# An eight-row ring in the first adjacency sweep, one-hots built four pairs at a time, and earlier, interleaved loads

### What is the reference?

```python
x = x + _L0_gnn_ref(_layernorm(x), adj, W, b)      # A @ (ln(x) @ W + b) / column sums of A
x = x + _L0_ffn_ref(_layernorm(x)[None], Wg, bg, W1, b1, W2, b2)[0]   # top 2 of 8 experts, gelu, D=256, F=1024
x = x + _L1_gnn_ref(_layernorm(x), adj, WL, bL)    # relu(norm(A + I) @ ln(x) @ WL.T + bL)
x = x + _L1_ffn_ref(_layernorm(x)[None])[0]        # elementwise: argmax of one-hots, shifts, add
```

### Which lines change?

In sweep 0 `xn` becomes a ring of eight rows (`xn_ring`), in space that the sums use later. GpSimd splits all 32 rows before its other work, VectorE makes all five pieces before it centres the weights, and ScalarE casts the rows four ahead of the degree sums, four rows to three tiles. The first eight adjacency tiles are loaded with no wait; the last three pieces of x move from ScalarE's DMA queue to SyncE's, behind adjacency tiles 1, 4 and 6, and the weights behind tile 7. ScalarE runs one square root early. TensorE transposes rows from tile 20, three per tile, instead of from tile 14, two per tile, and the work on W0 moves with it. Loads of x for the next layer are issued after each stored pair. The one-hots are built for four pairs by three VectorE operations, not for one pair by two. In the second block the second slot's transposes go into the first slot's first layer, and VectorE splits one quarter of the hidden values ahead of the second slot's rows.

```diff
--- before.py
+++ after.py
@@ -43,10 +43,10 @@
 LATE_UNIT0 = 28
 LATE_ROWS_UNIT = 24
 MIDDLE_RING = 4
-PSUM_HOTS = 40
 MORE_PAIRS = 2 * MAX_PAIRS
 ROW = D + E
-HOTS = 8
+HOTS = 4
+XN_RING = 8
 
 FLAG = 1.875
 SUM_SCALE = 0.25
@@ -199,6 +199,7 @@
     SUM_AT = w.at
     sum_hi = w("sum_hi", [P, DC, SWEEP], F16)
     sum_lo = w("sum_lo", [P, DC, SWEEP], F16)
+    xn_ring = Region(SUM_AT, w.at)("xn_ring", [P, XN_RING, D], F32)
     SUMS_END = w.at
     stats0 = w("stats0", [P, NT, 6], F32)
     mv0 = w("mv0", [P, NT, 2], F32)
@@ -220,8 +221,8 @@
     rows_early = w("rows_early", [P, 4, 2 * D], F16)
     xn8 = w("xn8", [P, G, D], F32)
     w = Region(SUM_AT, SUMS_END)
-    row_hot = [w(f"row_hot{i}", [P, P], F16) for i in range(HOTS)]
-    blk_hot = [w(f"blk_hot{i}", [P, BLOCKS], F16) for i in range(HOTS)]
+    row_hot = [w(f"row_hot{i}", [P, HOTS, P], F16) for i in range(2)]
+    blk_hot = [w(f"blk_hot{i}", [P, HOTS, BLOCKS], F16) for i in range(2)]
     chosen16 = [w(f"chosen16{k}", [P, NT, E], F16) for k in range(2)]
     mix = w("mix", [P, NT, E], F32)
     running = w("running", [P, NT + 1, E], F32)
@@ -240,6 +241,7 @@
     count_ps = pb[6][:, 0:P]
     past = pb[6][:, P:P + 2 * MAX_PAIRS * E].rearrange("p (s e) -> p s e", e=E)
     lack_ps = pb[5][:, 0:BLOCKS]
+    same_blk = [pb[k][:, 0:HOTS * BLOCKS].rearrange("p (q b) -> p q b", b=BLOCKS) for k in (4, 3)]
     inside = pb[0][:, 0:NT * E].rearrange("p (n e) -> p n e", e=E)
     total = pb[1][:, 0:NT * E].rearrange("p (n e) -> p n e", e=E)
     small = iter(range(0, 512, NT))
@@ -299,8 +301,9 @@
     def over_experts(ap):
         return ap.unsqueeze(2).broadcast_to([P, NT, E])
 
-    XT_FROM, ROWS_OUT_AT, ROWS_OUT_LAST = 14, 4, 20
+    XT_FROM, XT_EACH, ROWS_OUT_AT, ROWS_OUT_LAST = 20, 3, 4, 20
     PIECES = ((0, 2), (2, 6), (8, 8), (16, 8), (24, 8))
+    X_LATER = {1: 2, 4: 3, 6: 4}
 
     with nc.Block() as block:
 
@@ -310,12 +313,19 @@
                 sp.wait_ge(sem("unit_lo"), u + 1)
                 sp.dma_start(unit_f[u % 2][:, :], W1_unit[u]).then_inc(sem(f"unit_loaded{u % 2}"), 16)
 
+            def load_x(g):
+                at, tiles = PIECES[g]
+                sp.dma_start(agg[:, at:at + tiles, :], x_v[:, at:at + tiles, :]).then_inc(sem(f"x_loaded{g}"), 16)
+
             for s in range(NS):
                 for j in range(NT):
-                    sp.wait_ge(sem("adj_used"), s * NT + j + 1)
-                    sp.wait_ge(sem("deg_ready"), s * NT + j + 1)
+                    if s or j >= RING:
+                        sp.wait_ge(sem("adj_used"), s * NT + j + 1)
+                        sp.wait_ge(sem("deg_ready"), s * NT + j + 1)
                     sp.dma_start(adj_f[j % RING][:, :], adj_v[j, :, s * SWEEP:(s + 1) * SWEEP]).then_inc(sem(f"adj_full{j % RING}"), 16)
-                    if (s, j) == (0, 3):
+                    if s == 0 and j in X_LATER:
+                        load_x(X_LATER[j])
+                    if (s, j) == (0, RING - 1):
                         for dst, src in weights:
                             sp.dma_start(dst, src).then_inc(sem("weights_loaded"), 16)
                     if (s, j) in UNIT_AT:
@@ -387,24 +397,22 @@
             pool.iota(spare_i[:, :], [[1, 1]], base=T // 2, channel_multiplier=1).then_inc(sem("numbers_set"), 1)
             pool.iota(slots_i[:, :], [[SLOT, 2 * MAX_PAIRS]], base=0, channel_multiplier=0).then_inc(sem("numbers_set"), 1)
 
-            def split_row(n, i):
+            def split_row(n):
                 pool.wait_ge(sem("hid_hi_ready"), n + 1)
-                pool.tensor_tensor(feat0[:, n, 1, 0:LAST], xn[:, i, 0:LAST], feat0[:, n, 0, 0:LAST], ALU.subtract
+                pool.tensor_tensor(feat0[:, n, 1, 0:LAST], xn_ring[:, n % XN_RING, 0:LAST], feat0[:, n, 0, 0:LAST], ALU.subtract
                                    ).then_inc(sem("hid_lo_ready"), 1)
 
             pool.sem_inc(sem("hid_lo_ready"), 2)
-            for n in range(2 * G):
-                split_row(n, n % 2)
+            for n in range(NT):
+                split_row(n)
             pool.wait_ge(sem("weights_loaded"), 16 * len(weights))
             pool.wait_ge(sem("ones_set"), 6)
             pool.tensor_copy(w0s[:, 0, DC - 1, D:D + 1], ident[:, LAST % P:LAST % P + 1]).then_inc(sem("pick_set"), 1)
+            pool.wait_ge(sem("w0_centred"), 1)
+            pool.dma_start(w_f[LAST % P:LAST % P + 1, 0, DC - 1, :], b0.rearrange("(a n) -> a n", a=1)).then_inc(sem("b0_loaded"), 16)
             pool.wait_ge(sem("zrow_set"), 1)
             pool.dma_start(ln_rows[T:, :], zrow[:, :]).then_inc(sem("spare_zeroed"), 16)
             pool.dma_start(x_rows[T:, :], zrow[:, 0:D]).then_inc(sem("spare_zeroed"), 16)
-            pool.wait_ge(sem("w0_centred"), 1)
-            pool.dma_start(w_f[LAST % P:LAST % P + 1, 0, DC - 1, :], b0.rearrange("(a n) -> a n", a=1)).then_inc(sem("b0_loaded"), 16)
-            for n in range(2 * G, NT):
-                split_row(n, n % 2)
             pool.wait_ge(sem("spare_zeroed"), 32)
 
             def load_x_again(m):
@@ -429,18 +437,11 @@
             pool.wait_ge(sem("w0g_ready"), 2)
             for m in range(G):
                 load_x_again(m)
-            for n in range(G):
+            for n in range(2 * G):
                 low_row(n)
                 if n % 2:
                     store_pair(n - 1)
-            for m in range(G, G + G // 2):
-                load_x_again(m)
-            for n in range(G, 2 * G):
-                low_row(n)
-                if n % 2:
-                    store_pair(n - 1)
-            for m in range(G + G // 2, 2 * G):
-                load_x_again(m)
+                    load_x_again(G + n // 2)
 
             def split_middle(u):
                 pool.wait_ge(sem("middle_hi"), 2 * (u - W2_UNIT0) + 2)
@@ -491,8 +492,9 @@
             def rows(g):
                 at, tiles = PIECES[g]
                 for n in range(at, at + tiles):
-                    v.wait_ge(sem("hid_lo_ready"), n + 1)
-                    v.tensor_scalar(xn[:, n % 2, :], agg[:, n, :], mv0[:, n, 0:1], r[:, n:n + 1], ALU.subtract, ALU.mult
+                    if n >= XN_RING:
+                        v.wait_ge(sem("hid_lo_ready"), n + 1 + 2 - XN_RING)
+                    v.tensor_scalar(xn_ring[:, n % XN_RING, :], agg[:, n, :], mv0[:, n, 0:1], r[:, n:n + 1], ALU.subtract, ALU.mult
                                     ).then_inc(sem("xn_ready"), 1)
 
             def split_unit(u):
@@ -572,21 +574,17 @@
                 for e in range(E):
                     v.memset(rev[:, e:e + 1], float(E - e)).then_inc(sem("numbers_taken"), 1)
 
-            for g in range(3):
+            for g in range(len(PIECES)):
                 row_factors(g)
                 rows(g)
             centre_weights()
-            row_factors(3)
-            rows(3)
-            row_factors(4)
             split_unit(0)
-            rows(4)
-            split_w0()
             split_unit(1)
             for n in range(NT):
                 take_transposed(n)
                 if n == 10:
                     take_w0T()
+                    split_w0()
                 if n == 18:
                     split_unit(2)
             split_w0g()
@@ -750,16 +748,22 @@
                 st.did(v.tensor_copy(row[:, k, :], place_i[k]))
             st.wait()
 
-            for q in range(2 * NT):
-                n, k, i = q // 2, q % 2, q % HOTS
-                if q >= HOTS:
-                    v.wait_ge(sem("inverse_used"), q - HOTS + 1)
-                numbers = count_ps if q < PSUM_HOTS else count16[:, :]
-                v.tensor_scalar(row_hot[i][:, :], numbers, row[:, k, n:n + 1], None, ALU.is_equal
+            def over_pairs(numbers):
+                return numbers.unsqueeze(1).broadcast_to([P, HOTS, numbers.shape[1]])
+
+            def over_columns(values, n, columns):
+                return values[:, n:n + HOTS].unsqueeze(2).broadcast_to([P, HOTS, columns])
+
+            BATCHES = 2 * NT // HOTS
+            for q in range(BATCHES):
+                k, n, i = q // (NT // HOTS), q % (NT // HOTS) * HOTS, q % 2
+                if q >= 2:
+                    v.wait_ge(sem("inverse_used"), (q - 1) * HOTS)
+                v.tensor_tensor(row_hot[i][:, :, :], over_pairs(count_ps), over_columns(row[:, k, :], n, P), ALU.is_equal
                                 ).then_inc(sem("hot_ready"), 1)
-                v.tensor_scalar(blk_hot[i][:, :], numbers[:, 0:BLOCKS], blk[:, k, n:n + 1], val[:, n:n + 1],
-                                ALU.is_equal, ALU.mult).then_inc(sem("hot_ready"), 1)
-                if q == 4 * HOTS:
+                st.link(v.tensor_tensor(same_blk[i], over_pairs(count_ps[:, 0:BLOCKS]), over_columns(blk[:, k, :], n, BLOCKS), ALU.is_equal))
+                v.tensor_tensor(blk_hot[i][:, :, :], same_blk[i], over_columns(val, n, BLOCKS), ALU.mult).then_inc(sem("hot_ready"), 1)
+                if q == BATCHES // 2:
                     v.wait_ge(sem("exp_ready"), 1)
```

(68 more changed lines are left out.)

### What did one profiled run look like?

The page is one execution under the profiler, slowest core; times in us unless marked ns, Lnnn a source line. Parts: engine busy times, 40 slices in busy tenths (PEclk is TensorE's granted clock), DMA queues, the critical chain, the costliest instruction groups (busy, mean ns, idle before and its releaser), DMA issues. The chain is left out here.

```text
span 1104.5 us, 22260 instructions
## 1 busy us (share of the span) xinstructions
PE 969.2 (88%) x6724; PEld 630.4 (57%) x6725; DVE 569.1 (52%) x1723; ACT 406.5 (37%) x826; POOL 357.2 (32%) x416
## 2 busy tenths in 40 slices
PE   4649999999943499999999999999918999999993
PEld 1225444444521278989898989989813444444541
DVE  5633411216579765656566665656516525160754
ACT  3483666758678232323333232323202201010111
POOL 3310000012456424545454545455425320020110
PEclk9879999999975599999999999999968999999997
DMA  9556889899798322323232323232339987876770
GB/s 350 200 189 217 268 298 327 297 334 362 279 314 267 114 57 46 53 43 53 43 54 43 56 42 57 42 54 43 54 62 382 409 294 269 309 238 195 231 264 33
DMA packets 91266, 200.01 MB, mean 181 GB/s; under 512 B 13328, under 2 KB 47120, under 8 KB 91088
## 3 DMA queue, kind: packets, MB, share of 16 engines
q1 hardware_dynamic: 69248, 164.17, 43.0%
q0 software_dynamic: 17792, 31.02, 14.5%
q10 hardware_dynamic: 4176, 4.19, 1.1%
HBM read 176.41 MB, written 22.94 MB: 180 GB/s over the span
## 5 line engine op out<-in xcount | busy, mean ns | idle before, releaser
L927 PE MATMUL bank<-adj_f,feat 128*128 128x512 f16 x1024 | 245.0, 394 | 22.9 <-DMA adj_f<-in_adjT 22.9
L1206 ACT ACTIVATE act_f<-bank,b_sb 128x256 f32<-128x256 f32 x304 | 127.6, 471 | 291.5 <-PE bank L1151 291.5
L1151 PE MATMUL bank<-rT,experts 128*128 128x256 f16 x1824 | 208.3, 275 | 3.5 <-DVE rT L1219 3.5
L1172 PE MATMUL bank<-experts,act_h 128*128 x1824 | 205.3, 273 | 1.4 <-DVE y_f L1251 1.4
L1151 PEld LDWEIGHTS bank<-rT,experts 128*128 x1824 | 179.8, 99 | 26.0 <-issue 4.0
L1172 PEld LDWEIGHTS bank<-experts,act_h 128*128 128x128 f16 x1824 | 176.9, 98 | 21.5 <-issue 1.7
L1069 POOL DMA_INDIRECT x_rows<-y,token x76 | 121.8, 1603 | 194.2 <-DVE y L1258 166.3
L927 PEld LDWEIGHTS bank<-adj_f,feat 128*128 128x128 f16 x1024 | 97.8, 97 | 151.4 <-issue 21.4
L1591 PE MATMUL bank<-adj_g,feat 128*128 128x512 f16 x768 | 179.6, 387 | 0.0
L809 ACT ACTIVATE spent<-adj_f 128x1024 f16<-128x1024 f32 x128 | 135.1, 1055 | 40.8 <-DMA adj_f<-in_adjT 35.0
L1591 PEld LDWEIGHTS bank<-adj_g,feat 128*128 128x128 f16 x768 | 73.8, 96 | 93.7 <-issue 0.3
(11 more groups left out here) (259 smaller groups left out, 937.0 us busy)
## 6 DMA issues: line engine op xcount, KB each, us to landing
adj_f<-in_adjT SPq DMA_DIRECT2D x128, 512.0 KB, 6.2
adj_g<-in_adjT SPq DMA_DIRECT2D x72, 512.0 KB, 5.9
adj_early<-in_adjT SPq DMA_DIRECT2D x24, 512.0 KB, 6.8
adj_g<-in_adjT SPq DMA_DIRECT2D x48, 256.0 KB, 3.2
unit_f<-in_W SPq DMA_DIRECT2D x16, 512.0 KB, 7.5
stage<-in_W SPq DMA_DIRECT2D x12, 512.0 KB, 7.3
x_ring<-in_x POOLq DMA_DIRECT2D x16, 256.0 KB, 7.5
x_rows<-agg SPq DMA_DIRECT2D x4, 1024.0 KB, 10.4
```

The source lines that it names most:

```text
L927: last = pe.matmul(mine(s)[ib * DC + c][:, :], feat0[:, j, h, c * P:(c + 1) * P], adj_0[j % RING][:, ib * HALF_SWEEP:(ib + 1) * HALF_SWEEP ...
L1151: last = pe.matmul(pb[2 + q][:, k * SLOT:(k + 1) * SLOT], w1_part(e * DC + (f // FQ * W2_UNIT0 + c), wh)[:, (f % FQ) * P:(f % FQ + 1) * P] ...
L1172: last = pe.matmul(pb[6 + r][:, 0:D], act_h[i][:, ah, f, r * P:(r + 1) * P], experts[:, ds(e * DC + (W2_UNIT0 + f // UH), 1), wh, (f % UH) ...
L1206: last = a.activation(act_f[q][:, k, :], pb[2 + q][:, k * SLOT:(k + 1) * SLOT], ACT.Gelu, bias=b1_sb[:, ds(e * FC + (2 * q + k), 1)], scal ...
```

### What were the times without the change?

| what | us |
|---|---|
| median of three runs (1108.24 to 1108.98) | 1108.67 |
| profiled execution, its own time | 1106.47 |
| its span | 1104.5 |
| TensorE matmul busy | 969.2 (88%) |
| VectorE busy | 569.1 (52%) |
| ScalarE busy | 406.5 (37%) |
| GpSimd busy | 357.2 (32%) |
| mean granted TensorE clock | 0.939 of full |

### Faster or slower?

The edit saved 2.7% of the run time.

The changed kernel takes 1077.94 us (median of four runs, 1076.46 to 1079.21) for 1108.74 us before: the ratio is 0.9728, 95% interval 0.9715 to 0.974. That is 30.8 us less where 24.7 us were forecast, inside the stated range (1077 to 1094 us) but near its lower end. The profiled execution took 1078.02 us, with a span of 1076.1 us; the span of before was 1104.5 us.

A forecast was written before the change was run, and what follows sets the result against it. Sweep 0 was held by TensorE waiting for late adjacency tiles, behind slow row hand-off. From 1108.7 us, 19.5 (sweep 0), 5 (one-hots) and 0.5 (second slot's transposes) came off, giving 1083.7 us; expected 1084 us, range 1077 to 1094 us.

The forecast's parts named there:

- TensorE waits for adjacency tiles that were loaded late, because ScalarE's column sum stands behind the rows.: Sweep 0: ring slots come free only after ScalarE's column sum, itself behind rows handed on through two buffers, so TensorE waits.
- the empty stretch from 60 to 70 us: Sweep 0 before the change: TensorE busy 0.20 us there while DMA moves little, put down to late adjacency tiles.
- All 32 rows stand at about 52 us.: Sweep 0: with eight buffers and spread rows, VectorE runs through its pieces and has every row by about 52 us.
- Three rows per tile stretch the transposes and gate products from 17 to about 23 us.: Sweep 0, TensorE: 17 us of transposes and gate products become about 23 us, as three rows wait for their copies.
- 32 tiles at 1.71 us, 54.7 us.: Sweep 0: TensorE needs 1.71 us for each of 32 adjacency tiles, 54.7 us in all.
- 6 us of other waits: Sweep 0: 6 us of remaining waits, counted in the sum that starts from 13 us and gives about 99 us.
- Sweeps 1 to 3 shift along.: Sweeps after sweep 0: full of TensorE work, so they only move earlier with sweep 0's gain.
- its 99 us: Sweep 0: 13 us start, tiles, transposes and gate products, 6 us waits and 2 us before sweep 1; 19.5 us gained.
- Of 7 us that the one-hots save, 5 count, for ScalarE's late units end first of the others.: One-hot stage before the experts: batches save 7 us on VectorE, but ScalarE's last late unit ends at 367.6 us; 5 count.
- The earlier transposes of the second slot are worth 0.5 us.: Second slot: issuing its transposes earlier gains about 0.5 us.
- The way to slower, a clock at half speed through the last tiles: End of sweep 0: crowded transposes halve TensorE's clock; eleven tiles cost 19 us more, transposes 15 us, 1118 us; slower 0.04.

### Why the forecast held, and which steps of it did not

**Main cause.** About two thirds of the gain (19.9 of 28.4 us of span) lies in sweep 0, whose sums are taken at 98.8 us for 118.7 us. Before, TensorE stood 13.18 us at tile 14 for VectorE's copy of the first transposed row, and that copy stood behind 32 rows handed on through two buffers and behind the split of W0. Two parts of the change of similar size remove this wait: the later place of the transposes fills it with six more tiles, and the faster rows end it sooner. With the transposes moved to tile 20 and nothing else changed, the sums came at 107.4 us and the kernel took 1098.98 us for 1107.53. In the changed kernel with the transposes back at tile 14, the sums came at 105.0 us and the kernel took 1084.54 us for 1077.94. So the place gave 11.3 us alone and 6.2 us on top of the rest; the rows with their new orders gave 13.7 us alone and 8.6 us on top of the late place. Singly the two would be 25.0 us, together they are 19.9 us, since both remove the same wait.

Of the 8.6 us, the six more row buffers are 5.1 us: with two buffers the sums came at 103.9 us and the kernel took 1084.06 us. Between this and the 6.2 us of the place lies less than these marks vary by themselves (kernels with the same sweep 0 took the sums at 97.2 to 98.8 us). The other 3.5 us, of the spread casts, the early square root and the orders of VectorE and GpSimd, were not tried singly. The trace with two buffers has the rows done 1.9 us earlier than before (60.9 us for 62.8) and the first copy 4.5 us behind them for 6.6 us. The earlier loads are not in the gain: with the old loads the sums came at 97.4 us and the kernel took 1077.96 us.

**"TensorE waits for adjacency tiles that were loaded late, because ScalarE's column sum stands behind the rows."** Right, but half of the cause. The timeline of before shows 8.57 us of this ahead of 49.62 us, and with the late transposes alone another 3.73 us ahead of 62.02 us. But the empty stretch from 60 to 70 us, which the forecast put down to it as well, was the in-order wait of 13.18 us for the first transposed row. The releaser beside that wait says so. The forecast's own window did not fit either: it read that DMA moved little, yet the DMA engines were busy 0.79 of that stretch. The forecast knew the later place of the transposes only as a cost.

**"All 32 rows stand at about 52 us."** Right: VectorE is done with them at 50.4 us.

**"Three rows per tile stretch the transposes and gate products from 17 to about 23 us."** This step failed. In the changed kernel a tile with three rows takes 3.16 us, and 1.81 us of that are its adjacency matmuls, so a row costs 0.45 us:

```profile
69.73 1.97 PE L932 MATMUL bank<-adj_f,feat 128*128 128x512 f16 x8
71.54 0.38 PE L948 MATMUL bank<-ident,feat 128*128 128x128 f16 x4
...
72.89 1.97 PE L932 MATMUL bank<-adj_f,feat 128*128 128x512 f16 x8
```

With two rows per tile, in the kernel before, a tile took 2.83 us (77.26 to 80.09) and a row 0.51 us. So three rows per tile are no dearer than two; all 32 rows took about 16 us in the changed kernel. The single waits for a copy stayed at 1.0 us and less.

**"32 tiles at 1.71 us, 54.7 us."** This term was too small, and no trace here shows 1.71 us: the tiles above take 1.81 us (69.73 to 71.54). In the changed kernel the 32 tiles take about 62 us, as two stretches run slower still: the first 16 matmuls take 6.5 us, and the first tile behind the wait for the bias row takes 2.5 us.

**What was forecast at 6 us of other waits** came as 4.54 us for the bias row, whose load is issued behind GpSimd's 32 rows, 2.8 us for the first rows and an adjacency tile, and 0.80 us for the first copy; the matmuls on the weights are another 2 us. Tiles 7 us dearer and waits and weights 4 us dearer stand against transposes 7 us cheaper and a first matmul 2.7 us earlier (10.3 us for 13). That the sum for sweep 0 came out near the forecast is therefore partly luck: four terms of it were off and nearly cancel.

**"Sweeps 1 to 3 shift along."** They did, save 1.6 us: in every kernel whose last gate product follows tile 31 these sweeps take 193.1 us, for 191.5 us before. The changed kernel's timeline shows why: TensorE waits for VectorE to take the gate sums out of PSUM, and sweep 1 may not write there before:

```profile
98.56 0.24 PE L956 MATMUL bank<-wgx,xT 128*128 128x16 f16 x4
100.47 2.88 PE L932 MATMUL bank<-adj_f,feat 128*128 128x512 f16 x12 [1.66 <-DVE xg L567]
```

The forecast had 2 us for it, within its 99 us. Sweep 0 and this wait net 18.3 us, for 19.5 forecast.

**"Of 7 us that the one-hots save, 5 count, for ScalarE's late units end first of the others."** The mechanism was right, the size small. First to last one-hot operation shrank by 7.8 us, from 35.7 us to 27.9 us, and a batch takes 1.53 us, 24.5 us for all sixteen, as forecast (24). The late units end at 349.4 us in the changed kernel, VectorE is done at 348.1 us, and ScalarE's first work of the second block starts at 349.7 us, so the stage is now at the late units' bound. Before, they had ended at 367.6 us. The forecast took the slack up to the last one-hot (372.3 us), but VectorE then still makes the tokens from it, until 373.7 us, 6.1 us behind the late units. That is why 6.4 us counted and not 5. With single pairs put back the kernel took 1084.79 us.

**"The earlier transposes of the second slot are worth 0.5 us."** This is the most mis-sized term: 3.8 us in the trace, and 1080.76 us for 1077.94 with the order put back. TensorE stood 2.63 us ahead of the second slot's first layer, in a chain (first layer, activation, split, the next rows' copy) in which VectorE first finished the first slot's hidden values. The row of that hole stands in the trace of the kernel before, at 393.62 us, and TensorE is nearly full behind it (busy 99% to 100% of every window from 400 to 800 us), so it counts whole. By the end of the second slot's first layer 3.2 of the 3.8 us are there (22.1 us from the copy of the tokens, for 25.3 us); where the other 0.6 us come from is open.

```profile
391.00:396.00 5.00, 2.38 (x12) 1.72 (x13) 2.24 (x5) 0.51 (x2) 1.49 (x2) 0.75 0.05 9
```

In that window of the kernel before TensorE is busy 2.38 of 5 us at a granted clock of 0.75. In the changed kernel the window that answers to it (366.3 to 371.3 us) shows 5.00 us busy at 1.00.

**The way to slower, a clock at half speed through the last tiles, did not come.** The granted clock was 0.66 of full in the window of the 4.54 us wait, 60 to 70 us, and 1.00 in the five windows from 70 to 120 us, in which TensorE was busy 8.4 to 10.0 of 10 us. The late place itself did the opposite of what was feared: before, the clock was 0.50 between 60 and 70 us, within the wait of 13.18 us, and with the transposes late and nothing else changed it was 0.83 there.

In sum the terms were 19.5 + 5 + 0.5 = 25.0 us, and the trace has 18.3 + 6.4 + 3.8 - 0.1 = 28.4 us. The second slot gave 3.3 us more than forecast and the one-hots 1.4 us more, sweep 0 with the wait behind it 1.2 us less.

### What carries over to other kernels?

An engine that does its work in order turns one early dependent instruction into a wait for another engine's whole backlog: look for the longest idle time with its releaser. Moving the dependent instruction behind independent work costs a few lines and gave nearly as much here (11.3 us alone) as speeding up the producer (13.7 us alone). The two remedies don't add, and a term taken for small (the second slot's order) is worth a look at the timeline when its stage feeds an engine that is full for the next 400 us. A helper load (the bias row) that slides behind a long loop on its issuing engine comes back as a wait of its own: 4.54 us here, and issuing it earlier was not tried.

### What did the runs show of the hardware?

**A VectorE operation stood for a GpSimd one.** In the kernel before, the one-hots change at pair 40 from a float32 source in PSUM to a float16 source in SBUF. The second such operation took 2.15 us for a median of 0.30 us, and ended when GpSimd's running subtraction (two of 2.1 us from 359.49 us) ended:

```profile
359.49 4.20 POOL L447 TENSOR_TENSOR experts<-stage,experts 128x1024 f16<-128x1024 f32 x2 [3.28 <-ACT stage L886]
361.59 2.15 DVE L760 TENSOR_SCALAR blk_hot<-count,blk,val 128x80 f16<-128x80 f16 x1
363.66 0.24 DVE L758 TENSOR_SCALAR row_hot<-count,row 128x128 f16<-128x128 f16 x1
```

It happened again in the changed kernel with single pairs put back (2.15 us from 341.36 us, beside a GpSimd pair from 339.27 us), and not in the changed kernel itself, whose comparisons read the numbers from PSUM: its slowest blk_hot operation took 0.493 us. So 1.9 of the 7.8 us that the one-hots saved on VectorE are this stall. The Trainium skill, SBUF — State Buffer, section "Who interferes with whom", says that a VectorE instruction in a two-port mode and a GpSimd instruction exclude each other for a whole instruction and that the one that comes second fully blocks; the ends of these rows agree with that. That the float16 operation runs in such a mode is inferred from its shorter time, not shown.

**The float16 pairs were as fast as the batches.** From PSUM a pair cost 0.53 us (starts at 336.88 and 337.41), from float16 in SBUF 0.37 us (366.27 and 366.64), and a batch of four 1.53 us, 0.38 us a pair:

```profile
319.66 0.68 DVE L762 TENSOR_TENSOR row_hot<-bank,row 128x512 f16<-128x512 f32 x1
320.26 0.49 DVE L764 TENSOR_TENSOR bank<-bank,blk 128x320 f32<-128x320 f32 x1
320.78 0.49 DVE L765 TENSOR_TENSOR blk_hot<-bank,val 128x320 f16<-128x320 f32 x1
321.19 0.68 DVE L762 TENSOR_TENSOR row_hot<-bank,row 128x512 f16<-128x512 f32 x1
```

The batches gained only over the 40 pairs from PSUM (40 x 0.15 = 6 us) and by the stall that they avoid; over the other 24 they gained nothing. By 0.37 us a pair, 64 pairs from float16 would take 23.7 us for the 24.5 us of the batches, an estimate from these rows that was not tried; they would be open to the stall.
